# A two-layer attention and expert kernel: gathers in three buffers, and loads and a matmul moved

### What does this kernel compute?

```python
x = x + tanh(g_xattn[0]) * L0_xattn(layernorm(x), ctx)      # 16 heads of 8 channels, with projections
x = x + tanh(g_ffn[0])   * L0_ffn(layernorm(x))             # 32 experts, 4 per row, and a shared one
x = x + tanh(g_xattn[1]) * L1_xattn(layernorm(x), ctx, ctx) # 8 heads of 16 channels, no projections
x = x + tanh(g_ffn[1])   * L1_ffn(layernorm(x))             # 8 experts, 2 per row, and shared ones

def L1_xattn(q, k, v, gamma):                # per batch and head
    scores = einsum('bhdq,bhdl->bhql', qh, kh) * scale
    return gamma * einsum('bhql,bhdl->bhdq', softmax(scores), vh)

# end of L0_ffn: each row sums its 4 experts' rows
gathered = ye[e_flat, minimum(pos, CAP - 1)]
routed = (where(valid, gathered, 0) * topk_w).reshape(T, K, D).sum(axis=1)
```

### What was edited?

- The second attention starts one step earlier (step -7), the gathers of a batch are issued two steps ahead of DVE's sum and not one, into three buffers in turn and not two.
- Its denominators matmul comes at head 5 (the sixth) of a step and not at head 7.
- The second layer's expert weights are loaded in steps 9 to 16 and not in 0 to 7.
- In the first attention, x of batches 4 to 15 is loaded in two parts, and the holes of three QS buffers between them, all from SP behind its share of the first spread; before, SP loaded that x ahead of the spread, and ACT loaded the holes.

```diff
--- before.py
+++ after.py
@@ -106,7 +106,7 @@
         self.lead = H + 12 if self.first else H + 6
 
     def steps(self):
-        return range(-5 if self.first else -6, NB + 3)
+        return range(-5 if self.first else -7, NB + 3)
 
     def where(self, k):
 
@@ -148,7 +148,8 @@
     e.dma_start(QS[k:121 + k:8, :, :, :], pair).then_inc(A.sp[b % 2], 16)
 
 
-def attention_sp(e, w, A, M, loads):
+def attention_sp(e, w, A, M, loads, behind_first=None):
 
     H, NQ = A.H, A.NQ
 
@@ -183,6 +184,8 @@
 
                 if k == 2 and within(b2) and not A.first:
                     shift_rows()
+            if b1 == 0 and behind_first:
+                behind_first()
         else:
             if within(b5):
                 reciprocals()
@@ -211,7 +214,7 @@
     H = A.H
 
     for t in A.steps():
-        b0, b7 = t + 4, t + 6
+        b0, b7 = t + 4, t + 7
         bn, bx = (t + 5, t - 3) if A.first else (b0, -1)
         Q, S = M["QKc"][b0 % 2], M["QKs"][b0 % 2]
         if within(bx):
@@ -235,11 +238,11 @@
         gathers = range(K0) if not A.first and within(b7) else range(0)
 
         def gather(k):
-            w.wait_ge(A.ca, 3 * (b7 - 1))
+            w.wait_ge(A.ca, 3 * (b7 - 2))
             e.indirect_dma_start(
-                out=M["GA"][b7 % 2][:, T * k:T * k + T], out_offset=None, in_=M["ye_d"],
+                out=M["GA"][b7 % 3][:, T * k:T * k + T], out_offset=None, in_=M["ye_d"],
                 in_offset=bass.IndirectOffsetOnAxis(ap=M["GI"][:, b7, k:k + 1], axis=0),
-                bounds_check=E0 * CAP, oob_is_err=False).then_inc(A.ga[b7 % 2], 16)
+                bounds_check=E0 * CAP, oob_is_err=False).then_inc(A.ga[b7 % 3], 16)
 
         for k in gathers[0:2]:
             gather(k)
@@ -488,7 +491,7 @@
                     maxima(b2)
                 if k in (6, 7) and within(b3):
                     values(b3, 0, k - 6)
-                if k == 7 and within(b5):
+                if k == 5 and within(b5):
                     denominators(b5)
             meanwhile(t, k)
 
@@ -502,6 +505,9 @@
             w.wait_ge(M["w_x"], 16)
         if b >= U:
             w.wait_ge(M["w_x2"], 16)
+        if b >= 2 * U:
+            w.wait_ge(M["w_g"], 32)
         if not A.first:
             w.wait_ge(A.ca, 3 * (b + 1))
         e.bn_stats(M["st6"][b % 2][:, :], M["X"][:, b, :]).then_inc(A.stat, 1)
@@ -523,8 +529,8 @@
 
     def gathered(b, k):
 
-        xb, y = M["X"][:, b, :], M["GA"][b % 2]
-        w.wait_ge(A.ga[b % 2], A.ga0 + 16 * K0 * (b // 2 + 1))
+        xb, y = M["X"][:, b, :], M["GA"][b % 3]
+        w.wait_ge(A.ga[b % 3], A.ga0 + 16 * K0 * (b // 3 + 1))
         w.wait_ge(A.ca, 3 * b + k)
         if k == 0:
             got = e.tensor_tensor(y[:, 0:2 * T], y[:, 0:2 * T], y[:, 2 * T:4 * T], ALU.add)
@@ -1242,7 +1248,7 @@
 
 
         self.row, self.row0, self.wrow, self.wrow0 = X.row, 16 * NGRP, X.wrow, 16
-        self.gx, self.gx0 = X.ga, [16 * E0 // 8 + (16 * K0 * NB // 2 if n < 2 else 0) for n in range(8)]
+        self.gx, self.gx0 = X.ga, [16 * E0 // 8 + (16 * K0 * len(range(n, NB, 3)) if n < 3 else 0) for n in range(8)]
 
         self.gate, self.up, self.si, self.hu, self.fd, self.fx = (one(w) for w in ("gate", "up", "si", "hu", "fd", "fx"))
 
@@ -2002,7 +2008,7 @@
     M["LR"] = [M["QKc"][k][0:E0, :, :].rearrange("p a t -> p (a t)") for k in range(2)]
     M["XT0"] = M["QSall"][:, 0:4096].rearrange("p (a t) -> p a t", a=2)
     M["YE"] = [M["QKc"][k // 2][:, k % 2, :] for k in range(4)]
-    M["GA"] = [route[:, 1024 * n:1024 * n + 1024] for n in range(2)]
+    M["GA"] = [route[:, 1024 * n:1024 * n + 1024] for n in range(3)]
     M["XN1"] = M["XN"]
     M["XT1"], M["YT"] = M["XT0"], [spare[:, 1024 * n:1024 * n + 1024] for n in range(NB // 2)]
     M["OC1"] = M["RL"][:, :, :].rearrange("p a c -> p (a c)").bitcast(BF16).rearrange("p (n c) -> p n c", c=P)
@@ -2099,7 +2105,7 @@
 
         def expert_loads(e, n):
 
-            if 0 <= n < E1:
+            if within(n) and n < E1:
                 for nm in EXPERT_LOADS:
                     e.dma_start(M[nm][:, n, :, :], d[nm][:, n, :, :]).then_inc(M["w_f1"], 16)
 
@@ -2114,8 +2120,16 @@
                 load(e, M, d, nm).then_inc(M["w_w"], 16)
             for n in range(2, U):
                 context_load(e, L0, M, n)
-            e.dma_start(M["X"][:, U:NB, :], x_in[:, U:NB, :]).then_inc(M["w_x2"], 16)
-            attention_sp(e, w, L0, M, early_loads)
+            def behind_first():
+                e.dma_start(M["X"][:, U:2 * U, :], x_in[:, U:2 * U, :]).then_inc(M["w_x2"], 16)
+                for n in range(1, U):
+                    for got in holes(e, M, d, n):
+                        got.then_inc(hole, 16)
+                e.dma_start(M["X"][:, 2 * U:NB, :], x_in[:, 2 * U:NB, :]).then_inc(M["w_g"], 16)
+            attention_sp(e, w, L0, M, early_loads, behind_first)
             ffn0_sp(e, w, X, L0, M, d)
             all_done(e, w, 1)
             ffn0_sp_later(e, w, X, L1, M, d)
@@ -2140,14 +2154,7 @@
             w.wait_ge(M["w_g"], 16)
             e.activation(M["tg"][:, :], M["graw"][:, 0:4], ACT.Tanh).then_inc(gates, 1)
 
-            def stacks(t, m):
-                if t == -4 and 4 < m < 4 + U:
-                    for got in holes(e, M, d, m - 4):
-                        got.then_inc(hole, 16)
-            shared = ffn0_act_meanwhile(e, w, X, L0, M)
-            attention_act(e, w, L0, M, lambda t, m: (stacks(t, m), shared(t, m)))
+            attention_act(e, w, L0, M, ffn0_act_meanwhile(e, w, X, L0, M))
             ffn0_act(e, w, X, M)
             done(e)
             before, behind = ffn0_act_later(e, w, X, M), ffn1_act_meanwhile(e, w, G1, M)
@@ -2156,7 +2163,7 @@
             def at(t, m):
                 before(t, m)
                 if m == 3:
-                    expert_loads(e, t)
+                    expert_loads(e, t - 9)
                 behind(t, m)
 
             attention_act(e, w, L1, M, at)
```

### Where does the old version spend its time?

The page is one execution under the profiler, slowest core; times in us unless marked ns, Lnnn a source line. Parts: engine busy times, 40 slices in busy tenths (PEclk is TensorE's granted clock), DMA queues, the critical chain, the costliest instruction groups (busy, mean ns, idle before and its releaser), DMA issues.

```text
span 799.0 us, 13591 instructions
## 1 busy us (share of the span) xinstructions
PE 677.2 (85%) x4737; PEld 355.4 (44%) x4738; DVE 527.5 (66%) x1246; ACT 380.8 (48%) x628; POOL 323.6 (41%) x337
## 2 busy tenths in 40 slices
PE   2789999999999899788736877788988899898996
PEld 1233333333334357567413433344433366666773
DVE  3679888888996698254288866687766753333336
ACT  1138787878787343333426544566622103333320
POOL 2633444444102101762587745563010046666530
PEclk9999999999999999898957877999999999999999
DMA  8423434454301700794577978775330012222227
GB/s 222 104 69 95 117 96 114 122 154 122 110 29 40 258 14 8 183 181 131 154 178 203 235 159 212 191 183 136 94 115 26 2 53 78 81 81 80 71 84 262
DMA packets 105372, 96.83 MB, mean 121 GB/s; under 512 B 24093, under 2 KB 91194, under 8 KB 105050
## 3 DMA queue, kind: packets, MB, share of 16 engines
q1 hardware_dynamic: 93090, 67.21, 29.8%
q0 software_dynamic: 8352, 22.47, 12.5%
q10 hardware_dynamic: 3864, 6.30, 3.1%
HBM read 50.63 MB, written 15.88 MB: 83 GB/s over the span
## 4 chain that ended last, share of the span: by engine, by line
PE 51%; DVE 14%; issue 14%; POOL 12%; DMA 4%; ACT 2%; SPq 1%; another core or an unknown queue 1%; ACTq 0%; POOLq 0%; DVEq 0%
PE O L409 10%; PE S L366 9%; POOL spare L239 7%; PE ST L1441 6%; DVE mx L521 4%; PE ST L1367 2%; PE S L1458 2%; PE M L1458 2%; POOL QKc L248 2%; PE ST L374 2%; PE M L451 1%; PE M L457 1%; PE M L434 1%; DMA QS<-QKs 1%; POOL QKs L257 1%
## 5 line engine op out<-in xcount | busy, mean ns | idle before, releaser
L521 DVE TENSOR_REDUCE mx<-S 128x2 f32<-128x512 f32 x384 | 250.1, 683 | 42.5 <-PE S L366 40.4
L281 ACT ACTIVATE PX<-ST 128x1024 f32<-128x1024 f32 x192 | 196.4, 1024 | 118.2 <-PE ST L374 101.7
L366 PE MATMUL S<-QS 62*128 62x256 bf16 (+1 forms) x768 | 155.5, 300 | 66.8 <-DVE mx L521 41.0
L374 PE MATMUL ST<-QS 64*128 64x256 bf16 (+1 forms) x768 | 145.5, 285 | 0.0
L366 PEld LDWEIGHTS S<-QS 62*128 62x128 bf16 (+1 forms) x768 | 49.8, 99 | 185.4 <-DVE mx L521 107.7
L409 PE MATMUL O<-PX,VA 128*32 128x256 f32 x1536 | 128.0, 407 | 0.5 <-ACT OS L273 0.4
L239 POOL DMA_INDIRECT spare<-ye,GI x64 | 68.3, 1067 | 33.2 <-SPq L2082 17.6
L1552 POOL DMA_INDIRECT PX<-xn,TI x39 | 39.9, 1022 | 64.4 <-DVE K1n L1741 39.7
L374 PEld LDWEIGHTS ST<-QS 64*128 64x128 bf16 (+1 forms) x768 | 56.2, 99 | 14.9 <-issue 8.6
L711 POOL DMA_INDIRECT PX<-xn,TI x32 | 34.3, 1072 | 60.2 <-DVE spare L1094 44.1
L1441 PE MATMUL ST<-EGU,Cb 128*128 x156 | 54.3, 471 | 3.6 <-ACT Cb L1509 2.1
(11 more groups left out here) (294 smaller groups left out, 1104.9 us busy)
## 6 DMA issues: line engine op xcount, KB each, us to landing
QS<-QKs SPq DMA_DIRECT2D x186, 128.0 KB
EGU<-in_ew SPq DMA_DIRECT2D x16, 256.0 KB, 2.7
on<-OS SPq DMA_DIRECT2D x32, 128.0 KB
xn<-spare SPq DMA_DIRECT2D x8, 512.0 KB, 5.3
ye<-QKc SPq DMA_DIRECT2D x32, 128.0 KB
VA<-in_val SPq DMA_DIRECT2D x16, 256.0 KB
spare<-yt SPq DMA_DIRECT2D x16, 256.0 KB, 6.2
Cb<-in_ctx SPq DMA_DIRECT2D x31, 128.0 KB
```

Of the source, the lines that this page charges most:

```text
L281: e.activation(M["PX"][pair % 4][:, :], M["ST"][pair % 2][:, :], ACT.Exp, scale=A.scale).then_inc(A.exp, 1)
L366: got = e.matmul(M["S"][n % 2][:, 256 * a:256 * a + 256], QS[:, 0, 128 * a:128 * a + 128], QS[:, 1, :], start=True, stop=True)
L374: got = e.matmul(M["ST"][(NP * t + k // 2) % 2][:, 512 * u + 256 * a:512 * u + 256 * a + 256], QS[:, 1, 128 * a:128 * a + 128], QS[:, 0, : ...
L521: e.tensor_reduce(M["mx"][b % 2][:, :, A.row_of_max(head)], M["S"][n % 2][:, :].rearrange("p (a s) -> p a s", a=2), AX.X, ALU.max, negate= ...
```

### How fast was the old version?

| | |
|---|---|
| time before, median of 3 | 797.5 us (792.76 to 799.47) |
| profiled execution | 800.83 us, span 799.0 us |
| mean granted TensorE clock | 0.944 |
| busy: PE, DVE, ACT, POOL | 677.2 (85%), 527.5 (66%), 380.8 (48%), 323.6 us (41%) |
| chain that ended last | PE 51%, DVE 14%, issue 14%, POOL 12%, DMA 4% |
| first attention, about | 0 to 240 us |
| second attention, about | 384 to 590 us |
| L239, gathers | 64 instructions, 1067 ns each |
| L521, row maxima of S | 384 instructions, 683 ns each |

### Did it help?

New time over old: 1.014, so slower.

| | before | after |
|---|---|---|
| median | 795.2 us (787.1 to 803.4, 35 runs) | 807.1 us (796.9 to 813.9, 35 runs) |
| ratio, 95% interval | | 1.014, 1.0116 to 1.0165 |
| profiled execution, its span | 800.8 us, 799.0 us | 812.7 us, 810.9 us |
| mean granted TensorE clock in it | 0.944 | 0.933 |

The kernel became slower by 1.4%, about 11 us. Both lie some 5.6 us above their medians, so their difference, 11.9 us, can be followed from stage to stage. The times are those of the first or last instruction of a line.

A forecast was written before the change was run, and what follows sets the result against it. The second attention was taken as a loop of PE, DVE, ACT and GpSimd, none full, each waiting for the next. 797.5 - 3.5 - 14 + 4.5 = 784.5, leaned towards no change: 786 us, range 775 to 797.

The forecast's parts named there:

- 3.5 us saved at the start: First attention's start: moving x's second bulk load and the holes speeds the first spread, saving 3.5 us through to the end.
- 14 us saved in the second attention: Second attention's loop: earlier denominators and gathers remove most of 24.7 us of DVE waits; 14 us counted, some waits hidden.
- 4.5 us lost in its prologue: Second attention's prologue: a third batch's gathers ahead of the first rs on GpSimd delay the first scores by 4.5 us.
- a lean to no change: Whole kernel: the sum of 784.5 us moved to 786 us, since the loop may find another wait.
- the denominators two heads earlier: Second attention, 425 to 580 us: with earlier gathers, should take away most of DVE's 24.7 us, 13.3 us of it for denominators.
- DVE's 13.3 us: Second attention, 425 to 580 us: DVE's wait for the denominators, counted among the 24.7 us to be mostly removed.
- The way to slower that the prediction named: Second attention: GpSimd truly limits the loop, 4.5 us stay, head 5 blocks PE 0.7 us in 16 steps; 806 us, chance 0.06.
- The gathers, 11.4 us of waits removed: Second attention, 425 to 580 us: gathers a step earlier should remove most of DVE's 11.4 us of waiting for gathered rows.
- The expert weights, counted as nothing: Second attention: weights leave the busy half for steps 9 to 16, needed later still; nothing counted for them.

### Why was the prediction wrong?

The main cause of the slowdown is one line: the denominators matmul at head 5 of each step instead of head 7. With it alone put back, the changed kernel took 783.1 us (0.9835 of the kernel before); with it alone added to the kernel before, that took 808.7 us (1.0177). At head 5 the matmul stands in TensorE's order ahead of its own input, a row of reciprocals (rT) that SP sends by DMA, and TensorE waits 29.3 us for it.

The forecast was 786 us: 3.5 us saved at the start, 14 us saved in the second attention by shorter waits of DVE, 4.5 us lost in its prologue, and a lean to no change. That the change without head 5 comes near it, with 783.1 us, is luck: the 14 us counted a wait that this kernel still has, and the expert weights, which seem to bring 4 to 9 us there, were counted as nothing. In the traces the second attention, from its first S to its last output matmul, lost 9.9 us where 14 were to be saved.

- **The step that failed: the denominators two heads earlier take away most of DVE's 13.3 us of waiting for them.** DVE did stop waiting for them, but TensorE stood still instead, 29.3 us in all, since the matmul's own input had not landed: the reciprocals leave DVE at the start of a step, their DMA stands behind three spread DMAs in SP's program, and in the step at 480 us the matmul could start only 6.9 us behind the reciprocal, 4.4 us of it after the issue. DVE then waited for the scores behind that matmul, 30.6 us for 6.0 before. At head 7 the row had mostly arrived: from 425 to 580 us TensorE waited for it 0.8 us in the kernel before, and 4.8 us in the changed kernel with head 7. I read who waited for the matmul, and not how much slack the matmul had to its own input. With head 5 kept and the row issued ahead of the spread, the changed kernel took 787.9 us, which shows that the row's lateness is the cause and not the place of the matmul as such.
- **That DVE's 13.3 us lay on the path** is not borne out either. With head 7 and all else of the change the kernel still has 13.7 us of this wait, and took 783.1 us. With head 5 and the row issued early it has none of it from 425 to 580 us, and took 787.9 us: to remove the wait brought no gain that shows.
- **The way to slower that the prediction named**, GpSimd as the true limit of the loop, gave 806 us. The result, 807.1, is near it by luck, for the mechanism was another, and the terms named add up to 809.7 (797.5 - 3.5 + 4.5 + 16 times 0.7). It took 0.7 us a step for the matmul at head 5, which is about what the matmul takes itself; the wait in front of it was 2.3 us on average (29.3 us in 13 waits). GpSimd was not the limit, since head 7 alone brought 24 us. Its chance, 0.06, was much too low.
- **The start, 3.5 us saved**, was right: the first spread took 4.67 us for 8.11, the first S came 3.8 us sooner, and 3.7 us were left at the end of the first attention.
- **The prologue, 4.5 us lost to one more batch of gathers**, was right: 4.3 us, as the first gather of the second attention started 4.4 us earlier and its first S only 0.1 us.
- **The gathers, 11.4 us of waits removed**: these waits vanished, but with the earlier gathers alone the kernel took 0.9985 of the time before, with 1 inside the interval. With the prologue's 4.3 us added back they were worth 1.5 to 9.4 us by that interval, not 11.4.
- **The expert weights, counted as nothing**: with head 7 the late weights gain 1.1% by the ratios (0.9835 with them late, 0.9945 with them early), and 3.7 us by the times. With head 5 nothing of this is seen (1.014 late, 1.0117 early): there the late weights go with 5 to 6 us more in the last steps of the second attention, where in one step the row was taken 4.1 us after its issue beside them, and within 2.8 us without. So with head 5 they seem to work against the row. That the gain comes from leaving the busy first half was not shown by itself.

A page of the Trainium skill bears on the row: "DMA: Bandwidth & Descriptors", section "Queues, rings and completion order", says that SP's and ACT's queues run on the same 16 DMA engines, that each engine takes turns between the queues, and that it takes up one queue's descriptors in order, though they need not complete in order. The traces fit with that: with weights issued by ACT just ahead, a row issued by SP was taken after 4.1 us, and within 2.8 us in the same step without them.

By ratios on 795 us, the way from the kernel before to the changed one is: start and gathers 4 us gained (0.9945), late weights 9 us gained (0.9835), head 5 24 us lost (1.014). That these add up to the 11 us lost is no check of them, since each is the difference to the one before. Put into the kernel before by itself, head 5 cost 14 us, and the earlier gathers brought nothing that their interval shows.

### What carries over to other kernels?

Before an instruction is moved forward on an engine that works in order, measure how long its own last input has been there: here a wait of 13.3 us that the move took from DVE came back as 29.3 us of stops of TensorE and of all that stood behind them. A wait in the profile is worth something only if the engine that waits is on the path; the fastest kernel here kept 13.7 us of the very wait that was to go. A small DMA that a loop waits for is worth issuing ahead of the bulk ones: with head 5 this brought the time from 807.1 to 787.9 us. Parts of a change that share a resource should be timed apart, since here what the late weights bring hung on where the matmul stood.

### What did the hardware show that was not expected?

The same 8 KB row was taken 2.2 us after its issue in a quiet stretch, 3.9 and 4.1 us after it beside expert weights, and 2.0 to 4.8 us after it in the steps with spreads; issuing it ahead of the spread DMAs of its own step did not shorten that (3.1 to 4.8 us), only its issue came sooner. And from 460 to 500 us the granted clock was 0.74 to 0.83 in two kernels in which TensorE stopped for up to 3.9 and 4.5 us, the one for the row and the other for DVE's maxima, and 1.00 in one in which it stopped for 1.4 us at most; in the changed kernel with early weights, with stops of up to 3.6 us, it was 0.91 and 0.88.
